# A chain of attention and feed-forward layers on one core: ffn2 walked by token halves, with the opening of attention3 inside its second half

## What was changed

ffn2 takes all 16 chunks for the first token half and then all 16 for the second, so that each chunk's weights are split twice. The first half's result is added to x in unit 16. The context parts are made in eight successive units instead of eight alternate ones. What attention3 needs of the first half, that is the norm, the parts, their way through DRAM, eleven of the 64 maxima and the first turned block of them, is done by the units 16 to 31 of ffn2, with the banks 4 and 5 for the scores. attention3 then starts with top 11; its second norm is spread, and the parts of the second half are made by GpSimd after exponential sums 2, 6, 10 and 14. The diff, cut to its core:

```diff
+class Attention3Input:
+
+
...
+        self.nc, self.m = nc, m
+        late = m.packed[:, 2, :].bitcast(F32).rearrange("p (j n) -> p j n", n=D)
+        early = m.packed[:, 0:2, :].rearrange("p g n -> p (g n)").bitcast(BF16)
+        self.norms = [Norm(nc, ctx, sems, f"a3_{half}", late[:, half * HT:(half + 1) * HT, :]) for half in range(HALVES)]
+        self.parts = [sb("a3_parts", [P, HT, NC3, D], BF16)]
+        self.neg = sb("a3_negtop", [P, NT * H3, 4], BF16)
+        self.negT = sb("a3_negtopT", [4 * H3, NT, P], BF16)
...
+    def split(self, dve, j):
+        nc, xn = self.nc, self.norms[0].xn[:, j, :]
+        dve.wait_ge(self.norms[0].s_xn, j + 1)
+        for n, c in enumerate(self.at[:2]):
+            nc.vector.tensor_copy(self.parts[0][:, j, c, :], xn).then_inc(self.s_parts, 1)
+            dve.wait_ge(self.s_parts, 3 * j + n + 1)
+            nc.vector.tensor_tensor(xn, xn, self.parts[0][:, j, c, :], ALU.subtract).then_inc(self.s_chain, 1)
+            dve.wait_ge(self.s_chain, 2 * j + n + 1)
+        nc.vector.tensor_copy(self.parts[0][:, j, self.at[2], :], xn).then_inc(self.s_parts, 1)
...
+    def top_scores(self, pe, i, two_banks):
+        u = self.row_of(i)
+        if i % self.UT == 0:
+            pe.wait_ge(self.s_qop[i // self.UT], 32)
+        for e_ in range(2):
+            rows = slice(e_ * S, e_ * S + self.KR)
+            for qh in range(2):
+                mm = self.nc.tensor.matmul(two_banks[:, e_ * 512 + qh * D:e_ * 512 + (qh + 1) * D],
+                                           self.queries(rows, u)[:, qh * P:(qh + 1) * P], self.m.kop[rows, u, :], start=True, stop=True)
+        mm.then_inc(self.s_s, 1)
+
...
+    def top(self, dve, i, two_banks):
+        dve.wait_ge(self.s_s, i + 1)
+        self.nc.vector.tensor_reduce(self.neg[:, self.row_of(i), :], two_banks[:, :].rearrange("p (i n) -> p i n", n=D), X, ALU.max,
+                                     negate=True).then_inc(self.s_top, 1)
...
-def ffn2(nc, sems, m, bank):
+def ffn2(nc, sems, m, bank, following):

     NF = F2 // P
     SLOTS = 3
-    UNITS = [(f, half) for f in range(NF) for half in range(HALVES)]
+    UNITS = [(f, half) for half in range(HALVES) for f in range(NF)]
     NU = len(UNITS)
     ALL = slice(None)
+    TOPS = NU - following.TOPS - 1
+    TURN = TOPS + H3
+    top_at = {n: n - TOPS - (n > TURN) for n in range(TOPS, NU) if n != TURN}
...
+                for j in range(HT):
+                    following.store_queries(sp, j)
+                    following.load_queries(sp, j)
+                following.tops_of(sp, 0)
                 sp.wait_ge(s_kop, 64)
+                for j in range(HT):
+                    sp.wait_ge(following.s_qop[j], 32)
+                sp.wait_ge(following.s_row[0], 32)
...
-                    pe.wait_ge(s_wl, 2 * (f + 1))
+                    pe.wait_ge(s_wl, 2 * (n + 1))
...
-                for half in range(HALVES):
-                    transpose_norm(nc, pe, norms[half], m.ident, (bank[4 + 2 * half], bank[5 + 2 * half]), s_xT[half])
+                transpose_norm(nc, pe, norms[0], m.ident, (bank[4], bank[5]), s_xT[0])
                 gate_up(0)
+                transpose_norm(nc, pe, norms[1], m.ident, (bank[6], bank[7]), s_xT[1])
                 for n in range(NU):
                     if n + 1 < NU:
                         gate_up(n + 1)
+                    if n in top_at:
+                        if n == TOPS:
+                            pe.wait_ge(s_kop, 64)
+                            pe.wait_ge(s_x, HALVES)
+                        else:
+                            pe.wait_ge(following.s_top, top_at[n])
+                        if n == TURN + 1:
+                            pe.wait_ge(following.s_negT_sb, 1)
+                        following.top_scores(pe, top_at[n], m.two_banks[2])
+                    if n == TURN:
+                        following.turn_tops(pe, 0, bank[4])
                     down(n)
...
+                def weights_high(n):
+                    if n >= SLOTS:
+                        act.wait_ge(s_down, n - SLOTS + 1)
+                    for to, of in chunk(n % NF):
+                        nc.scalar.copy(w.high((ALL, n % SLOTS, to)), of).then_inc(s_wh, 1)
...
-                    if half and f + 2 < NF:
-                        weights_high(f + 2)
-                    if half and 1 <= f <= NT:
+                    if n == 0:
+                        turned_high(1)
+                    if n + 2 < NU:
+                        weights_high(n + 2)
+                    if 2 <= n < NT + 2:
+                        j = n - 2
                         for c in repeats:
-                            act.wait_ge(s_cp, 3 * (f - 1) + K_PARTS[c] + 1)
-                            nc.scalar.copy(c_parts[:, f - 1, c, :], c_parts[:, f - 1, at_first[K_PARTS[c]], :]).then_inc(s_again, 1)
+                            act.wait_ge(s_cp, 3 * j + K_PARTS[c] + 1)
+                            nc.scalar.copy(c_parts[:, j, c, :], c_parts[:, j, at_first[K_PARTS[c]], :]).then_inc(s_again, 1)
+                    if n == NF:
+                        following.norms[0].scalar(nc, act, m.eps)
+                    if NF < n <= NF + HT:
+                        following.repeat(act, n - NF - 1)
...
+
+                def add(half):
+                    dve.wait_ge(s_down, NF * (half + 1))
+                    for j in range(HT // 2):
+                        t = half * HT + 2 * j
+                        xs = m.x_all[:, t:t + 2, :].rearrange("p j n -> p (j n)")
+                        nc.vector.tensor_tensor(xs, xs, bank[4 + t // 2][:, :], ALU.add).then_inc(s_x, 1)
+
...
                 for half in range(HALVES):
                     norms[half].vector_stats(nc, dve, m.x_all[:, half * HT:(half + 1) * HT, :])
-                for half in range(HALVES):
-                    norms[half].vector_rstd(nc, dve)
-                norms[1].vector_shift(nc, dve)
+                norms[0].vector_rstd(nc, dve)
                 for j in range(HT):
                     norms[0].vector_xn(nc, m.x_all, j)
...
+                norms[1].vector_rstd(nc, dve)
+                for j in range(HT):
+                    norms[1].vector_xn(nc, m.x_all[:, HT:, :], j)
+                turned_low(0)
                 weights_low(1)
                 for n, (f, half) in enumerate(UNITS):
...
                     nc.vector.tensor_tensor(h[:, n % 2, :], g[:, n % 2, :], bank[2 + n % 2][:, :], ALU.mult).then_inc(s_h, 1)
+                    if 1 <= n <= NT:
+                        split_context(n - 1, 0)
                     dve.wait_ge(s_hh, n + 1)
                     nc.vector.tensor_tensor(hs.low((ALL, n % 2)), h[:, n % 2, :], hs.high((ALL, n % 2)).bitcast(F32),
                                             ALU.subtract).then_inc(s_hl, 1)
-                    if half and f + 2 < NF:
-                        weights_low(f + 2)
-                    if half == 0 and 1 <= f <= NT:
-                        split_context(f - 1)
...
+                    if n == 0:
+                        turned_low(1)
+                    if n + 2 < NU:
+                        weights_low(n + 2)
+                    if 1 <= n <= NT:
+                        split_context(n - 1, 1)
+                    if n == NF:
+                        add(0)
+                        dve.wait_ge(s_x, HALVES)
+                        following.norms[0].vector_stats(nc, dve, m.x_all)
+                    if n == NF + 1:
+                        following.norms[0].vector_rstd(nc, dve)
+                        for j in range(HT):
+                            following.norms[0].vector_xn(nc, m.x_all, j)
+                    if NF < n <= NF + HT:
+                        following.split(dve, n - NF - 1)
+                    if n in top_at:
+                        following.top(dve, top_at[n], m.two_banks[2])
+                    if n == TURN:
+                        following.turned(dve, 0, bank[4])
+                add(1)
...
+    SPLIT_LATE = (2, 6, 10, 14)
+    NORM_LATE = 3

     products = []
     for i in range(AHEAD + NP):
         if i >= AHEAD:
             products.append(("exp", i - AHEAD))
-        if i < NP:
+        if given.TOPS <= i < NP:
             products.append(("top", i))
-        if i % UT == 1 and 1 <= i // UT <= NT:
+        if i % UT == 1 and 2 <= i // UT <= NT:
...
                 lay_values(0)
-                for j in range(HT, NT):
-                    split_late(j)
                 lay_values(1)
                 for i in range(NP):
                     pool.wait_ge(s_exp, i + 1)
                     if i >= NE:
                         pool.wait_ge(s_o, (i - NE) // 2 + 1)
                     nc.gpsimd.tensor_tensor(both[:, i % NE, :, :], e[:, i % NE, :, 0, :], e[:, i % NE, :, 1, :], ALU.add).then_inc(s_both, 1)
+                    if i in SPLIT_LATE:
+                        split_late(HT + SPLIT_LATE.index(i))
                     if i % UT == 5 and i > UT and i // UT + 1 < NT:
```

(95 more changed lines are left out.)

165 lines of the change are left out of this document (80 added, 85 removed).

## The computation

```python
# ffn2: gated, hidden width 2048
gate = xt @ Wg.T; up = xt @ Wu.T
out = (gelu_tanh(gate) * up) @ Wd.T
# attention3: a query is a norm of x, key and value are the context
qh = q.reshape(B, h, dq, Lq)      # h = 8, dq = 8, Lq = 256
kh = k.reshape(B, h, dq, Lk)
qk = einsum('bhdq,bhdl->bhql', qh, kh) / sqrt(dq)
ret = gamma * einsum('bhql,bhdl->bhdq', softmax(qk, axis=-1), vh)
```

## Baseline

| | before |
|---|---|
| median of 3 runs | 950.42 us (949.88 to 952.45) |
| the profiled execution's own time | 946.65 us |
| its span | 944.9 us |
| TensorE busy in the span | 729.3 us (77%) |
| VectorE, ScalarE, GpSimd busy | 725.8, 511.9, 288.0 us |
| ffn2: first norm statistics to last add | 475.8 to 621.8 us |
| TensorE busy in 500 to 560 us | 60.00 of 60 us, granted clock 1.00 |
| attention3: first to last VectorE instruction | 623.34 to 769.7 us |
| granted clock 630 to 660 us | 0.50 |
| sixteenth exponential begins | 681.71 us |
| ScalarE and VectorE busy, 680 to 700 us | 11.27 (x12), 17.35 us |
| first instruction of the next layer | 771.03 us |

### Its profile

How to read it: one execution, slowest core, us unless ns; L and a number is a source line. 1 busy time by engine, 2 the same in 40 slices (tenths; PEclk the granted TensorE clock), 3 DMA queues, 4 the chain that set the end, 5 groups by cost and what they waited for, 6 DMA issues and landing times. The chain is left out here.

```text
span 944.9 us, 15420 instructions
## 1 busy us (share of the span) xinstructions
PE 729.3 (77%) x5679; PEld 484.3 (51%) x5679; DVE 725.8 (77%) x1277; ACT 511.9 (54%) x795; POOL 288.0 (30%) x350
## 2 busy tenths in 40 slices
PE   5966647777776648965779999925888859899997
PEld 4753313333332225753658888821322325788886
DVE  5997569999999976988956654478788674787776
ACT  1595348788778837852565443334555654334332
POOL 2800067766666630001000000026777840000000
PEclk9997855555555558996889999965998979999999
DMA  9358035655566510110000019625200011111101
GB/s 317 120 112 182 28 68 88 106 107 102 101 101 100 91 35 20 37 35 12 0 1 2 1 42 163 67 67 135 56 16 3 3 52 34 51 51 49 36 18 45
DMA packets 150075, 62.67 MB, mean 66 GB/s; under 512 B 118896, under 2 KB 145648, under 8 KB 150000
## 3 DMA queue, kind: packets, MB, share of 16 engines
q1 hardware_dynamic: 148784, 61.39, 31.3%
q10 hardware_dynamic: 1216, 0.30, 0.1%
HBM read 26.67 MB, written 7.41 MB: 36 GB/s over the span
## 5 line engine op out<-in xcount | busy, mean ns | idle before, releaser
L1022 ACT ACTIVATE a_probs_pair<-banks,a_bias,a_qscale 128x1024 uint8<-128x1024 f32 x128 | 154.4, 1208 | 41.1 <-DVE a_bias L1070 35.1
L1066 DVE TENSOR_REDUCE a_top<-banks 128x1 f32<-128x1024 f32 x128 | 155.5, 1215 | 10.8 <-PE banks L921 10.8
L905 POOL CAST a_probsT<-a_probs_pairT 128x1024 bf16<-128x1024 uint8 x128 | 128.6, 1042 | 56.2 <-DMA a_probs_pairT<-a_probs_pair 29.5
L921 PE MATMUL banks<-kT,a_qT 48*128 48x512 bf16 x256 | 77.5, 605 | 56.8 <-ACT a_probs_pair L1022 53.5
L2130 ACT ACTIVATE a_e<-banks 128x1024 f32<-128x1024 f32 x64 | 65.0, 1023 | 49.6 <-PE banks L2063 48.3
L1986 POOL TENSOR_TENSOR w2T<-a_e 128x512 f32<-128x512 f32 x64 | 80.5, 1273 | 28.3 <-ACT a_e L2130 28.3
L2179 DVE TENSOR_REDUCE a_negtop<-banks 128x4 bf16<-128x1024 f32 x64 | 75.7, 1212 | 16.2 <-PE banks L2051 15.9
L921 PEld LDWEIGHTS banks<-kT,a_qT 48*128 48x128 bf16 x256 | 13.4, 101 | 92.7 <-ACT a_probs_pair L1022 83.6
L932 PEld LDWEIGHTS banks<-v,a_probsT 128*128 128x128 bf16 x1024 | 35.4, 105 | 45.1 <-issue 24.7
L2430 DVE SCALAR_TENSOR_TENSOR x<-banks,f_comb,x 128x256 f32<-128x256 f32 x128 | 55.5, 476 | 0.2 <-PE banks L2311 0.2
L2280 PE MATMUL banks<-f_xT_high,f_w_high 128*128 128x512 f32 x136 | 53.8, 396 | 0.0
(11 more groups left out here) (314 smaller groups left out, 1863.7 us busy)
## 6 DMA issues: line engine op xcount, KB each, us to landing
f_w_raw<-in_L_ffn_experts_gate_up SPq DMA_DIRECT2D x16, 256.0 KB, 2.8
k_parts_dram<-a_kop SPq DMA_DIRECT2D x4, 768.0 KB, 10.5
a_kop<-k_parts_dram SPq DMA_DIRECT2D x2, 1536.0 KB, 19.5
q_parts_dram<-a_parts SPq DMA_DIRECT2D x32, 96.0 KB, 2.0
w2T<-q_parts_dram SPq DMA_DIRECT2D x16, 192.0 KB, 3.5
w2T<-in_L_ffn_w_gating SPq DMA_DIRECT2D x2, 1024.0 KB, 11.0
f_w_raw<-in_L_ffn_experts_down SPq DMA_DIRECT2D x16, 128.0 KB, 2.8
x<-in_x SPq DMA_DIRECT2D x2, 512.0 KB, 5.1
```

Of the source, the lines that this page charges most:

```text
L905: nc.gpsimd.tensor_copy(aT[:, k % NV, e_, :, :].rearrange("p c q -> p (c q)"), twoT[:, k % NA, :, :].rearrange("p c q -> p (c q)").bitcast(U8)
L921: mm = nc.tensor.matmul(bank[2 * (u % NS) + c][:, :], qT[rows, j % 2, h, :], m.kT[rows, h, :], start=True, stop=True)
L1022: nc.scalar.activation(two[:, k % NA, :].bitcast(U8).rearrange("p (n two) -> p n two", two=2)[:, :, u % 2], m.two_banks[u % NS][:, :], ACT ...
L1066: nc.vector.tensor_reduce(top[:, at], m.two_banks[u % NS][:, :], X, ALU.max, negate=True).then_inc(s_top, 1)
```

## Expected

The prediction took TensorE to bound ffn2 and a chain at half the granted clock to hold attention3's opening. Its terms, 950.4 - 24 + 16, gave 942.4 us; it predicted 942.5 us, with a range of 934 to 951 us.

## Measured

Faster: a run takes 0.77% less time than it did.

The changed kernel took 943.39 us (median of four runs, 942.39 to 944.56), the kernel before 950.36 us beside it; the ratio is 0.9923, with a 95% interval of 0.9903 to 0.9942: 7 us, or 0.8%, faster.

The account below looks back on a forecast made before the run.

Parts of the forecast that it names:

- The middle: ffn2's units 16 to 20: add, norm with ScalarE's table change and four splits on a loaded VectorE cost some 9 us.
- The opening gone: attention3's start: first exponential 4 to 5 us after it, 27 us earlier; 3 us given back, gain 24 us.
- The maxima in ffn2: ffn2, on TensorE's path: eleven score products of four 256-column matmuls, 0.12 us each, add 5 us.
- The first half of ffn2: ffn2's first eight units: second weight split and context parts fill VectorE to about 4.3 us, costing 1 to 2 us.
- The sum: Whole kernel: 24 us gained in attention3 and 16 us added to ffn2 take 950.4 us to 942.4 us.

## Afterwards

### Why the prediction's time was right, and where its steps were not

The change was forecast at 942.5 us and measured at 943.39 us, against 950.36 us before: a ratio of 0.9923 (0.9903 to 0.9942). The main cause is that attention3 lost its opening. It shrank from 147.73 to 124.07 us, while ffn2, which now carries the opening's work for the first half, grew from 147.53 to 163.72 us. What makes this pay are the eleven row maxima. With all 64 of them left in attention3 and all else as in the change, ffn2 was 5.7 us shorter and attention3 12.6 us longer, and the ratio was 1.0015 (0.9992 to 1.0037): no gain that can be told from noise. In attention3 the maxima ahead of the first exponential go one after the other through VectorE at 1.14 us, with TensorE busy for 4.4 of 10 us at half the clock, while in ffn2 one costs a unit of 4.18 us only 0.52 us more. (A unit is one chunk of ffn2's hidden width for one half of the tokens; units 16 to 31 are the second half's. The middle is units 16 to 20.) The norm and the DRAM way alone took 11.1 us off attention3 for 7.6 us in the middle of ffn2; the 3.3 us of ffn2's new start used up the rest.

- **The opening gone.** The forecast had the first exponential 27 us earlier, 3 us given back, 24 us of gain. Measured: 28.4 us earlier, 4.7 us given back, 23.7 us of gain; that the gain is so near is luck in part, since two misses of 1.4 and 1.7 us cancel. The cause named for the loss, GpSimd's splits of the second half among the sums, is only part of it. With these splits behind the sums 2, 10, 18 and 26 instead of 2, 6, 10 and 14 they cost 2.0 us less, and TensorE's wait of 2.55 us for a sum, with granted clock 0.58 and 0.57 behind it, was gone. The other 2.7 us were lost ahead of the sixteenth exponential, in a stretch that begins at clock 0.50 and holds the second norm; it wasn't tried which of these it is.
- **The maxima in ffn2.** Forecast 5 us for eleven; units 23 to 27, with one each, were 4.70 us long, which makes 5.7 us for eleven, and taking them out gave 5.7 us back. The forecast put each of their matmuls at 0.12 us; by 0.52 us for four it is 0.13.
- **The first half of ffn2.** Forecast 1 to 2 us, because second weight split and context parts would fill VectorE to 4.3 us a unit. This step failed. Behind the first few, the units stayed at 4.18 us to the hundredth: the first piece of a context part runs where VectorE waits 0.69 us for ScalarE's high part, which I had counted as work on top. In its place stood a cost that I hadn't seen, 3.2 us at the start. Gate and up of the first half are issued ahead of the second half's transposes; that starts them no earlier (8.79 us after the first statistics, 8.77 before), but only eight transposes and a wait of 2.74 us stand ahead of them, and they run at granted clock 0.50, where sixteen transposes and a wait of 0.78 us had brought it to 1.00. This is about 2.4 us; about 1.0 us more are the second half's transposes, which now stand between products. With the old start put back, ffn2 was 3.24 us shorter, and with the order of ffn2 alone in the kernel before, the kernel was about 3 us slower.
- **The middle.** Forecast 9 us for add, norm, change of table and four splits on a loaded VectorE; measured 7.7 us. The size was near, the reason half right. Most of it isn't the sum of VectorE's work but what of it stands in series between one unit's low part and the next unit's product: first add, statistics, root and two table loads (unit 16 is 8.33 us), then the norm and a whole split (6.47 us), with TensorE idle for 2.76 us and at half clock behind it. Leaving out the root alone, which only prices it, since the layer needs it, moved the wait one unit on and gave 2.2 us; with the splits in two pieces besides, the same work gave 5.2 us. In that last kernel the two units that hold a split and a maximum, 5.1 us each, have VectorE at work without a wait, so there the sum of its work is the limit after all. The splits in pieces were tried only with the root left out; what they give with it in place is open.
- **The sum.** The terms, with 0.5 us less at ffn2's end, add up to -23.7 + 3.2 + 5.7 + 7.7 - 0.5 = -7.6 us, where the stages of the two traces have -7.5. The forecast's -24 and +16 came out as -23.7 and +16.2. That ffn2 matched so well is partly luck: 1.3 us too much in the middle and 1 to 2 us for the context parts made up for most of the 3.2 us of the start, which the forecast did not have.

### What to carry to other kernels

Work that is cheap beside a busy TensorE and dear at the head of a stage is worth moving, even across a barrier: price each piece on both sides. Here a maximum was worth it (0.52 against 1.14 us), and the norm with its DRAM way barely (7.6 against 11.1 us), so that a start worse by 3.3 us was enough to undo it. Where VectorE and ScalarE hand each other one unit's data, count the extra work by its place: in a gap that waits anyway it is free (units of 4.18 us with half a context part there), behind the last step of a unit it delays the next as soon as it outlasts the idle time there (units of 4.96 us with a whole split of 1.8 us). And when a first matmul is to start earlier, look at whether its operand is there earlier; otherwise work of TensorE is taken from in front of it for nothing, and the clock may not have risen when it starts.

### What the runs showed of the hardware

Waits of TensorE of 2.2 to 2.8 us, in a stage that had run at granted clock 1.00, were each followed by a stretch at 0.50 to 0.69: behind the wait of 2.76 us in unit 17 of ffn2 (0.50 from 572 to 574 us), behind that of 2.55 us in attention3 (0.58 and 0.57 over 8 us), and behind one of 2.23 us in ffn2 of the kernel without the norm's root (0.69 over 4 us). A wait of 1.45 us in the kernel with GpSimd's splits further apart was followed by 0.58 over 4 us, but a wait of the same length in the changed kernel (at 671 us) was not (1.00 from 665 to 681 us), and waits of 0.2 to 0.5 us in ffn2 left it at 1.00. So such a wait costs more than its length: behind that of 2.76 us six matmuls of 512 columns started 0.43 us apart instead of 0.23, which is 1.2 us more.

At ffn2's start the clock was low before the wait, and what matters is when it rises. With the old start put back, sixteen transposes over 3.35 us, begun at 0.50, had it at 1.00 when the first product came 0.70 us later. In the changed kernel, behind eight transposes over 1.97 us and a wait of 2.74 us it stayed at 0.50 for all twelve first products (0.43 us apart, 5.3 us instead of 2.8) and was 1.00 from the second set on.

The Trainium skill, page "TensorE: Matmul & The Clock Gate", section "HAM oscillation — how this bites in real kernels", describes a matmul loop in which TensorE waits for DMA in each pass and begins the next at the low clock. The falls in the middle of ffn2 and in attention3 agree with it in kind; here the waits were for VectorE and GpSimd, and lasted 2.2 to 2.8 us.
